# A recommendation kernel: softmax weights, rank one-hot and vocabulary numbers move to a PSUM bank, and the category one-hot takes two comparisons

## The diff under test

The network's last matmul writes into a free column of psM1, and the setup's last-row scores use one PSUM bank in place of two. The bank that this frees holds the rank one-hot (`is_at`), the softmax weights (`e9`) and a copy of the vocabulary numbers (`voc`), which were in SBUF. The nine comparisons of `find_ids` with a column of `vocab` each become one over 8 x 128 elements and one over 128, and they now come behind the exponentials of their chunk.

```diff
-        is_at = sb("is_at", [P, G, G])
...
-        e9 = sb("e9", [P, SLOTS + 1])
...
-        psY = psum("psY", [P, 512])
+        psZ = psum("psZ", [P, 512])
+        Z_E = G * G
+        Z_VOC = Z_E + SLOTS + 1
+        Z_END = Z_VOC + NV + 1
+        is_at = psZ[:, 0:Z_E].rearrange("p (r g) -> p r g", g=G)
+        e9 = psZ[:, Z_E:Z_VOC]
+        voc = psZ[:, Z_VOC:Z_END]
...
-        last_ps = (psL1, psY)
+        last_ps = psL1
...
-                    act.activation(dst, psY[:, 0:1], ACT.Copy).then_inc(y_read, 1)
+                    act.activation(dst, psM1[:, P:P + 1], ACT.Copy).then_inc(y_read, 1)
...
-                    if k >= 2:
-                        pe.wait_ge(last_h1, k - 1)
-                    pe.matmul(last_ps[k % 2][0:D, :], w_last[:, :], itemT[0:D, k * N:(k + 1) * N],
+                    if k >= 1:
+                        pe.wait_ge(last_h1, k)
+                    pe.matmul(last_ps[0:D, :], w_last[:, :], itemT[0:D, k * N:(k + 1) * N],
...
+            chain(dve.tensor_copy(voc, vocab[:, :]))
...
-                                  e9[:, :].rearrange("p (j o) -> p j o", o=1).broadcast_to([P, SLOTS + 1, AW]),
+                                  e9.rearrange("p (j o) -> p j o", o=1).broadcast_to([P, SLOTS + 1, AW]),
...
-            def find_ids(g):
-                dve.wait_ge(xT_done, g + 1)
-                for k in range(NV + 1):
-                    ins = dve.tensor_scalar(hot[:, k, :], wide[:, k // NV, bass.ds(g * P, P)], vocab[:, k:k + 1],
-                                            None, ALU.is_equal)
-                ins.then_inc(hot_ready, 1)
+            def find_ids(g, t):
+                dve.wait_ge(weighted, t + 2)
+                dve.wait_ge(xT_done, g * 2 + 2)
+                dve.tensor_tensor(
+                    hot[:, 0:NV, :],
+                    wide[:, 0, bass.ds(g * P, P)].rearrange("p (o n) -> p o n", o=1).broadcast_to([P, NV, P]),
+                    voc[:, 0:NV].rearrange("p (k o) -> p k o", o=1).broadcast_to([P, NV, P]), ALU.is_equal)
+                dve.tensor_tensor(hot[:, NV, :], wide[:, 1, bass.ds(g * P, P)],
+                                  voc[:, NV:NV + 1].broadcast_to([P, P]), ALU.is_equal).then_inc(hot_ready, 1)
```

More of the change, by code:

```diff
@@ L207, in build @@
         psM1 = psum("psM1", [P, 512])
-        psY = psum("psY", [P, 512])
+        psZ = psum("psZ", [P, 512])
+        Z_E = G * G
+        Z_VOC = Z_E + SLOTS + 1
+        Z_END = Z_VOC + NV + 1
+        assert Z_END <= 512
+        is_at = psZ[:, 0:Z_E].rearrange("p (r g) -> p r g", g=G)
+        e9 = psZ[:, Z_E:Z_VOC]
+        voc = psZ[:, Z_VOC:Z_END]
         ids_loaded = sem("ids_loaded")
@@ L474, in _ @@
                         act.wait_ge(last_l2, k - 1)
-                    act.activation(hl1[:, k % 2, :], last_ps[k % 2][0:D, :], ACT.Relu, bias=bias_last[:, :]
+                    act.activation(hl1[:, k % 2, :], last_ps[0:D, :], ACT.Relu, bias=bias_last[:, :]
                                    ).then_inc(last_h1, 1)
@@ L569, in chunk @@
                 act.wait_ge(masked, t + 1)
-                act.activation(e9[:, :], score9[:, :], ACT.Exp, bias=neg_max[:, :]).then_inc(weighted, 1)
+                act.activation(e9, score9[:, :], ACT.Exp, bias=neg_max[:, :]).then_inc(weighted, 1)
                 layer0()
@@ L735, in logit @@
                     pe.wait_ge(m1_ready, g1)
-                    pe.matmul(psY[:, 0:1], m1[:, :], mw2[:, :], start=True, stop=True).then_inc(y_done, 1)
+                    pe.matmul(psM1[:, P:P + 1], m1[:, :], mw2[:, :], start=True, stop=True).then_inc(y_done, 1)
                 if isinstance(slot, int):
@@ L816, in _ @@
             dve.memset(x_all[:, 0, :], 0.0)
-            dve.memset(e9[:, :], 1.0)
+            dve.memset(e9, 1.0)
             dve.memset(itemT[:, G * P:(G + 1) * P], 0.0)
@@ L1134, in _ @@
                     sort_step(next_before + 1)
-                find_ids(g)
+                find_ids(g, t)
                 last_chunk = load_last(dve, g)
```

## What the kernel has to compute

```python
hist = hist_W[history_seq]                          # 2048 x 200 x 64
t = i_emb[:, None, :]
feat = concat([hist, tb, hist * t, hist - t], -1)
h = relu(feat @ aW0 + ab0); h = relu(h @ aW1 + ab1)
scores = (h @ aW2 + ab2)[..., 0]
scores = where(history_seq == 0, -1e9, scores)
pooled = einsum('bl,bld->bd', softmax(scores), hist)
x = concat([u_emb, i_emb, c_emb, d_emb, user_dense, item_dense, pooled], -1)
h = relu(x @ mW0 + mb0); h = relu(h @ mW1 + mb1)
return sigmoid((h @ mW2 + mb2)[..., 0])
```

## The kernel as it stood

| what | value |
|---|---|
| time, median of 3 runs | 1177.47 us (1176.78 to 1180.9) |
| span of the profiled execution | 1176.6 us |
| busy: PE, DVE, ACT, POOL | 738.9, 634.9, 398.8, 873.3 us |
| chain that ended last | POOL 62%, issue 28%, POOLq 6%, others 1% or less each |
| first and last history gather start | 76.6 us, 1149.4 us |

### Its profile

The page is one execution under the profiler, slowest core; times in us unless marked ns, Lnnn a source line. Parts: engine busy times, 40 slices in busy tenths (PEclk is TensorE's granted clock), DMA queues, the critical chain, the costliest instruction groups (busy, mean ns, idle before and its releaser), DMA issues.

```text
span 1176.6 us, 15863 instructions
## 1 busy us (share of the span) xinstructions
PE 738.9 (63%) x2654; PEld 407.5 (35%) x2655; DVE 634.9 (54%) x1929; ACT 398.8 (34%) x838; POOL 873.3 (74%) x902
## 2 busy tenths in 40 slices
PE   1556566676665665766657567666666677757665
PEld 1243333334332332433324333333333343424343
DVE  7705446456464554645556464646465665646443
ACT  0213333333332333333333333333343333333333
POOL 7777777777777777777777777777777777777770
PEclk9758888888788788887788888888787887777787
DMA  7661141111111111121111111111111111111210
GB/s 113 56 27 27 26 27 26 26 27 25 27 26 26 26 26 26 27 26 27 26 27 26 26 26 26 26 26 27 26 26 26 27 25 27 26 26 26 27 26 5
DMA packets 55774, 33.70 MB, mean 29 GB/s; under 512 B 40035, under 2 KB 40983, under 8 KB 55767
## 3 DMA queue, kind: packets, MB, share of 16 engines
q0 software_dynamic: 28800, 30.40, 17.2%
q1 hardware_dynamic: 22048, 2.47, 1.6%
q10 hardware_dynamic: 4919, 0.76, 0.5%
HBM read 33.08 MB, written 0.01 MB: 28 GB/s over the span
## 4 chain that ended last, share of the span: by engine, by line
POOL 62%; issue 28%; POOLq 6%; DVE 1%; PE 1%; DMA 1%; ACT 0%; DVEq 0%; ACTq 0%; SPq 0%
POOL hist_in L352 58%; POOLq L395 5%; POOL x_all L352 2%; POOL hist_ids L352 1%; POOLq L397 1%; DMA hist_in<-in_hist_W,idx 1%; DVE scratch L835 0%; POOLq L387 0%; DVE row_count L836 0%; POOLq L391 0%; DMA hist_nat<-in_history 0%; POOLq L402 0%; PE psT L675 0%; POOLq L75 0%; POOLq L392 0%
## 5 line engine op out<-in xcount | busy, mean ns | idle before, releaser
L352 POOL DMA_INDIRECT hist_in<-in_hist_W,idx x844 | 816.9, 968 | 257.1 <-issue 255.6
L675 PE MATMUL psT<-ident,hist_pe 128*128 128x128 f32 x452 | 103.1, 369 | 297.9 <-ACT hist_pe L534 297.8
L1031 DVE TENSOR_TENSOR pT<-psT,itemT 128x512 f32<-128x512 f32 x113 | 78.1, 692 | 251.3 <-ACT hT L563 210.9
L675 PEld LDWEIGHTS psT<-ident,hist_pe 128*128 128x128 f32 x452 | 64.8, 180 | 347.9 <-ACT hist_pe L534 333.8
L746 PE MATMUL psL<-itemT,w_item 128*128 (+1 forms) x226 | 185.0, 915 | 0.0
L534 ACT ACTIVATE hist_pe<-hist_in 128x512 f32 (+1 forms) x113 | 71.0, 628 | 298.2 <-SPq L334 298.0
L752 PE MATMUL psL<-hT,w_hist 128*128 128x512 f32 x226 | 154.4, 771 | 0.0
L1045 DVE TENSOR_REDUCE rows_x<-prod 128x585 f32 x113 | 135.4, 1198 | 17.9 <-DVE prod L1040 15.5
L1040 DVE TENSOR_TENSOR prod<-rows_x,e 128x585 f32<-128x585 f32 x113 | 87.2, 772 | 90.8 <-ACT e L570 54.3
L776 PEld LDWEIGHTS psS<-w,h 128*128 128x128 f32 x448 | 101.5, 278 | 96.4 <-issue 96.4
L762 PE MATMUL psL<-h,w 128*64 128x256 f32 x448 | 73.1, 405 | 91.1 <-ACT h L553 91.1
(11 more groups left out here) (198 smaller groups left out, 763.7 us busy)
## 6 DMA issues: line engine op xcount, KB each, us to landing
hist_in<-in_hist_W,idx POOLq DMA_INDIRECT x844, 2.4
idx<-rows_all SPq DMA_DIRECT2D x116, 4.0 KB
hist_nat<-in_history SPq DMA_DIRECT2D x4, 400.0 KB, 4.6
hist_ids<-in_history,hist_row POOLq DMA_INDIRECT x16, 3.6
x_all<-in_item_W,row_ids POOLq DMA_INDIRECT x16, 5.3
x_all<-in_user_W,row_ids POOLq DMA_INDIRECT x16, 5.4
dense_nat<-in_user_dense SPq DMA_DIRECT2D x1, 200.0 KB, 6.2
mw<-in_mW ACTq DMA_DIRECT2D x1, 128.0 KB
```

What stands on the lines that cost most here:

```text
L352: return pool.indirect_dma_start(out=dst, out_offset=None, in_=table, in_offset=bass.IndirectOffsetOnAxis(ap=ids, axis=0))
L675: ins = pe.transpose(psT[:, q * P:(q + 1) * P], hist_pe[:, q * P:(q + 1) * P], ident[:, :])
L1031: dve.tensor_tensor(pT[:, :].rearrange("p (q n) -> p q n", q=PAIRS), psT[:, :].rearrange("p (q n) -> p q n", q=PAIRS), item, ALU.mult).the ...
```

## On the chip

Run time went down by 1.6%.

The changed kernel takes 1158.89 us (median of 4 runs, 1158.39 to 1162.24), against 1177.49 us for the kernel before; the ratio is 0.9844, with a 95% interval of 0.9822 to 0.9866. The span of the profiled execution is 1156.6 us, where it was 1176.6 us.

A forecast was written before the change was run, and what follows sets the result against it. The prediction took GpSimd's serial gathers to set the pace; removing 0.93 x 19.4 = 18 us of their excess (20 us if 942 ns is undisturbed), with the tail unchanged, gave 1158.5 us, range 1154 to 1165 us.

The forecast's parts named there:

- GpSimd's chain of gathers sets the pace: From 77 to 1149 us GpSimd issues one gather after another, pausing about 0.30 us between two; 844 history gathers fill 816.9 us.
- The excess of the mean gather over the median is waiting under VectorE operations with two SBUF inputs, 18 to 20 us of which goes: History gathers: mean exceeds median by 23 ns x 844 = 19.4 us; PSUM operands save 18 us, or 20 us.
- About nine tenths of the excess falls under the product, the dense pick and the comparisons: In 220 us read gather by gather, these three hold about nine tenths; key and mask operations, with a small remainder, stay.
- The danger: a PSUM operand in second place spares nothing, and the 1,024-wide comparison holds a gather in each group: VectorE operations: gathers still held, the comparison adding 16 x 0.5 = 8 us, so 1185 us; slower by over 0.5%: 0.03.
- The setup loses its second PSUM accumulator at no cost: Setup: one ScalarE wait of some microseconds, where ScalarE and TensorE idle over 11 us before the first gathered rows land.
- The end of the kernel keeps its length: Tail after the last gather: 27 us, expected unchanged.

## Looking back

### Why the prediction was right

The main cause of the 18.6 us is that VectorE's once-per-chunk product no longer reads two SBUF operands, and so no longer holds the gather that GpSimd starts under it. With the softmax weights alone put back into SBUF the kernel took 1174.06 us against 1158.89 us, and the gathers were 13.4 us longer (811.8 us against 798.4 us). The rest is the dense pick and the comparisons, which held gathers for 2.7 and 1.1 us before and for nothing after.

- *GpSimd's chain of gathers sets the pace.* Right. The gathers became 18.5 us shorter in total (816.9 to 798.4 us), their idle time stayed (257.1 and 257.2 us), and the last gather starts 18.4 us earlier (1149.4 to 1131.0 us).
- *The excess of the mean gather over the median is waiting under VectorE operations with two SBUF inputs, 18 to 20 us of which goes.* Right in mechanism and size. Median 945 before, 944 ns after; the longest 1669 before, 1134 ns after. An added multiplication per chunk, which nothing needs, cost 18.3 us with both inputs in SBUF (1177.15 us) and nothing with one input in PSUM (1158.87 us), at 766 and 758 ns each. The Trainium skill, SBUF — State Buffer, section "Who interferes with whom", states that a VectorE instruction with two SBUF inputs contends with a GpSimd instruction that reads SBUF. The traces here agree: the gathers, which take their row numbers from a tile in SBUF, take up to 1.67 us under two SBUF inputs in the kernel before, and 0.94 to 0.95 us in the changed kernel under the operations that now have one input in PSUM. But two SBUF inputs are not the whole condition: some operations that read one tile in SBUF hold gathers too. Before, 14 of the 29 gathers that start under the nine comparisons (one tile and one number per partition each) were held. In the kernel with the added multiplication and its PSUM input, a gather that starts under a single-input key operation takes 1.01 us:

```profile
335.09 0.27 DVE L912 TENSOR_SCALAR key_wrap<-hist_ids 128x200 f32 x1 [0.26 <-issue]
335.16 1.01 POOL L360 DMA_INDIRECT hist_in<-in_hist_W,idx  x1 [0.30 <-issue]
```

These holds are short, at most 0.12 us. The reduction that follows the product, which also reads one tile in SBUF, holds none of the 91 gathers that start under it in the changed kernel.
- *About nine tenths of the excess falls under the product, the dense pick and the comparisons.* Right. By the timeline they had 14.7, 2.7 and 1.1 us, together 18.5 us of 20.2 us, and the key and mask operations 1.6 us. What these cost still stands, with 2.0 us after.
- *The danger: a PSUM operand in second place spares nothing, and the 1,024-wide comparison holds a gather in each group.* The first half did not come about: the comparison, product and dense pick all have their PSUM operand second, and none of the 85 gathers that start under them is long. The second half would have come about with the vocabulary numbers in SBUF: with them alone put back the kernel took 1169.98 us, and its 16 held gathers lost 0.72 us each, where 0.5 us was reckoned.
- *The setup loses its second PSUM accumulator at no cost.* Right: the first history gather starts at 76.7 us, 76.6 before.
- *The end of the kernel keeps its length.* This term was off by 1.7 us in the profiled executions. From the start of the last gather to the end it was 27.3 us before and 25.6 us after, so the spans differ by 20.0 us (18.3 + 1.7), while the times, medians of four runs, differ by 18.6 us. Nearly all of it lies in one chunk, in which TensorE's clock differed; the rest is the last pick of the probabilities, whose mask moved with the change (0.43 us, 0.58 us before). Mean granted clock by stretch of the end, before and after (times, then busy us of PE, PEld, DVE, ACT and POOL, then the clock):

```profile
1154.00:1161.00 7.00, 5.86 (x19) 3.14 (x19) 2.68 (x6) 3.30 (x7) 0.00 (x0) 0.76 0.01 1
```

```profile
1135.70:1142.00 6.30, 5.17 (x23) 2.79 (x24) 3.28 (x7) 3.95 (x9) 0.00 (x0) 1.00 0.01 1
```

In this stretch TensorE was granted the full 2.4 GHz throughout in the changed kernel, and a mean of 0.76 of it before, so part of it was run at 1.2 GHz. Ahead of it, TensorE had been without a matmul for 2.1 us in the changed kernel and for 4.0 us before. From one copy of landed rows to the next took 4.98 us (1135.37 to 1140.35) against 6.53 us (1153.68 to 1160.21). The place of the operands does not settle which it is. Of the other kernels that carry the change, the one with the weights back in SBUF and the one with the vocabulary numbers back took 4.98 and 4.99 us at the full clock. The two with an added multiplication, one with its second input in SBUF and one in PSUM, took 6.66 and 6.60 us at a mean of 0.74. Each of these is one execution, and what decides the clock here stays open.

The dense pick's part was not run alone; it rests on the timelines of before and after. GpSimd's other time, 0.94 us for a gather and 0.30 us between two, stays as it is, and that bounds all such gains here: the operations that still hold gathers cost 2.0 us, and no more than that is left of this kind.

### What to carry to other kernels

Where GpSimd's indirect DMAs set the pace, look at the spread of their durations: here the excess of the mean over the median was time lost to VectorE, and the timeline names the operation under which each long one starts. Move one small, broadcast operand of VectorE's long two-input operations into a spare PSUM bank: here the operation stayed as long (772 and 766 ns), and the gathers were no longer held. Do not join small operations into one long one with two SBUF inputs beside such a chain: here such a joined comparison cost 0.7 us for each, where the nine small ones had cost 1.1 us in all 16 groups together.

### What the hardware showed beyond that

The hold is very regular. A gather that starts under a product with two SBUF inputs takes longer by what is left of the operation, less about 0.13 us. At 630.08 us, with the weights back in SBUF, 0.58 us of the product were left (629.89 + 0.77 - 630.08) and the gather took 0.45 us over 0.94. At 620.36 us, with the vocabulary numbers back in SBUF, 1.02 us of the comparison were left and it took 0.90 us over. Under the dense pick the figure is 0.17 to 0.18 us. With 0.13 us or less left, nothing is lost. A gather that starts before the operation is not held: in the timeline of the added multiplication with two SBUF inputs, the first gather below starts 0.09 us ahead of it and takes 0.94 us. The second pair shows the other side: when the gather starts within some 0.04 us after the operation, the gather takes its 0.94 us and the operation is the one that is longer, 0.83 us in place of 0.76 us.

```profile
604.70 0.94 POOL L360 DMA_INDIRECT hist_in<-in_hist_W,idx  x1 [0.30 <-issue]
604.79 0.76 DVE L1056 TENSOR_TENSOR prod<-rows_x,twin 128x585 f32<-128x585 f32 x1
...
643.99 0.83 DVE L1056 TENSOR_TENSOR prod<-rows_x,twin 128x585 f32<-128x585 f32 x1
644.02 0.94 POOL L360 DMA_INDIRECT hist_in<-in_hist_W,idx  x1 [0.30 <-issue]
```

With an input in PSUM the product shows neither: in the changed kernel it took 0.765 to 0.768 us wherever a gather fell.

So what such an operation costs depends on where in GpSimd's cycle of some 1.25 us (0.94 and 0.30) it falls. The chunk's order ties the two together, so the loss need not be that of an even spread: 0.72 us for a joined comparison with its numbers in SBUF, where an even spread gave 0.48 us, and 18.3 us for a multiplication added to each chunk, where the product of the same length had cost 14.7 us.
